# A graph-attention kernel: its two node tables made in one pass, and in two

## The chip, the cores and the metric

The kernel runs on one core of a Trainium2 chip. The core has TensorE (matmuls; PE in the rows, its weight load PEld), VectorE (DVE), ScalarE (ACT), GpSimd (POOL) and SyncE (SP), which here only issues DMAs. Each engine follows its own instruction list in order and waits at semaphores. The metric is device time in microseconds, lower is better. The program is launched once.

## The reference

One layer of a graph network over 12,500 nodes and 200,000 edges sorted by destination, all in float32, 128 features, 8 heads of 16:

```python
h  = layer_norm(x) * ln1_w
xl = h @ lin_l_w.T + lin_l_b          # needed at the source of each edge
xr = h @ lin_r_w.T + lin_r_b          # needed at the destination of each edge
e  = edge_attr @ lin_edge_w.T
z  = leaky_relu(xl[src] + xr[dst] + e, 0.2)
logits = einsum('ehc,hc->eh', z, att)
alpha  = segment_softmax(logits, dst)
attn   = segment_sum(xl[src] * alpha, dst) + attn_bias
x1 = x + attn
x2 = x1 + relu(layer_norm(x1) * ln2_w @ fc_w.T) @ proj_w.T
out = layer_norm(x + x2)
```

## The kernel before

**Opening.** DVE works out from the bounds of the edge blocks which items there are (`tabs`, `item_i`, `minus_base`), with five small matmuls between, scales the weights by the layer-norm weights and clears tiles. The semaphore `tables` ends this.

**Table pass.** The two tables `xl_tab` (float32 rows) and `xr_tab` (each float32 row split into three bfloat16 parts, high, middle, low) are written to HBM for all nodes, in 33 batches of 384 rows (`batches`, L270; three batches for each turn of its loop, so a branch after each third). SP loads a batch of rows into `px` (L320, three buffers). DVE takes mean and variance (L756, L761), ACT makes the reciprocal deviation (L579, L581), DVE normalises into `phn` (L750), PE transposes it three times (L449), ACT copies it out of PSUM (L587), PE multiplies it with the 256 columns of both weights (L455), and DVE adds the bias into `pf` (L767). The left half of `pf` is stored as `xl_tab` (L325). Of the right half ACT makes the high part (L593), POOL subtracts it (L402), ACT makes the middle part (L595), POOL the low one (L404), and SP stores the three (L329). Every step works one or more batches behind the one before it. SP's list has, for each batch b: load b, store the left rows of b-4, store the right rows of b-4. It is in order, so a load waits behind the stores written ahead of it.

**Items.** Then come 112 items, each 1,792 edges (14 columns of 128) against one block of 128 nodes, run by `items` (L242) as a pipeline five deep: work on item w goes on beside that on w-1 to w-4. For each item POOL issues 14 indirect DMAs (L416), each of which fetches 128 rows of `xl_tab` by the source indices in `edg`, into one of four buffers of `gx`. SP loads `edg` and `drow` (L349, L350) and then the edge features `ea` and 128 rows of `xr_tab` (L358, L359). PE adds up z in PSUM (L469 edge features, L471 the gathered rows, L478 the destination rows by one-hot matrices), ACT and DVE do the leaky relu, the logits and the running softmax, and DVE multiplies the gathered rows into the message `msg` (L939). That product is the last reader of `gx`: POOL may fill the buffer of item w only after the message of item w-4:

```python
if not (isinstance(w, int) and w < UN):
    pool.wait_ge(v_msg, done(w, UN))
```

What sets the order around the change is thus each engine's own list, the ring sizes (three for the table pass, four for `gx`) and the semaphores. Nothing reorders the lists.

## Time and profile before

| | |
|---|---|
| time, median of 3 runs | 2441.56 us (2436.87 to 2443.56) |
| span of the profiled execution, first to last instruction | 2437.0 us |
| launch to the end of the opening | 0 to 20.6 us |
| table pass, first statistics to last store issued | 20.6 to 127.1 us |
| first gather to last gather | 134.2 to 2376.3 us |
| after the last gather | 60.7 us |
| POOL over the span | 1832.5 us busy, 75% |

No time of the profiled execution other than its span is recorded; the medians of the runs lie 4.6 us above it, which is taken as what lies around the span. In the page each engine has its busy time, then come 40 slices of 61 us, then the chain of work that ended last, then the costliest groups of instructions. "Idle before" is the time in which an engine did nothing ahead of the instructions of a group, with what ended it. "Issue" there means that it waited for nothing that the profile shows.

### The profile page before, as it was taken

How to read it: one execution, taken by the hardware profiler on the slowest of the kernel's cores; microseconds unless marked ns; L12 is line 12 of the kernel's file. 1: busy time of each engine (PE TensorE's matmuls, PEld its weight loads, DVE VectorE, ACT ScalarE, POOL GpSimd, SP SyncE). 2: the span in 40 equal slices, each digit the busy share in tenths (PEclk: the TensorE clock that was granted, in tenths of full speed). 3: DMA queues.
4: the chain of work that ended last, by engine and by line, in shares of the span. 5: the costliest groups of instructions: out<-in, count | busy, mean ns of one | idle time of the engine just before them, and what ended most of it. 6: DMA issues, size and time to landing. Idle time of an engine off the chain costs nothing.

```text
span 2437.0 us, 62897 instructions
## 1 busy us (share of the span) xinstructions
PE 2015.8 (83%) x20579; PEld 1948.7 (80%) x20579; DVE 1790.6 (73%) x5179; ACT 1400.1 (57%) x3078; POOL 1832.5 (75%) x1644
## 2 busy tenths in 40 slices
PE   4637988888888888888888888888888988888886
PEld 3437888888888888788888788888788888888886
DVE  7927777777768677767777777778777867777775
ACT  3625656565656565656656565656565656565654
POOL 4667777777777777777777777777777777777770
PEclk9968999999989999999999899989898989899997
DMA  4733333333434333333333333333333333333330
GB/s 138 230 119 105 108 109 106 108 108 105 119 95 124 92 118 103 109 102 113 105 106 105 107 105 107 106 107 106 106 106 106 106 107 105 107 106 108 106 104 9
DMA packets 169331, 264.32 MB, mean 108 GB/s; under 512 B 52304, under 2 KB 125392, under 8 KB 169296
## 3 DMA queue, kind: packets, MB, share of 16 engines
q1 hardware_dynamic: 119120, 161.02, 21.3%
q0 software_dynamic: 50176, 102.86, 16.1%
q8 instruction: 18, 0.29, 0.1%
q14 instruction: 17, 0.14, 0.0%
HBM read 240.18 MB, written 23.56 MB: 108 GB/s over the span
## 4 chain that ended last, share of the span: by engine, by line
POOL 41%; issue 22%; PE 19%; DVE 9%; DMA 6%; ACT 2%; SPq 0%; ACTq 0%; POOLq 0%; DVEq 0%
POOL gx L416 40%; PE pag L485 6%; DMA gx<-xl_tab,edg 5%; PE pz L469 4%; PE pz L471 4%; PE pz L478 3%; DVE lg L795 2%; PE pnd L501 1%; DVE msg L939 1%; DMA px<-x_in 1%; ACT zr L607 1%; DVE zl L789 1%; POOL pres L402 0%; DVE mblk L876 0%; DVE accs L885 0%
## 5 line engine op out<-in xcount | busy, mean ns | idle before, releaser
L416 POOL DMA_INDIRECT gx<-xl_tab,edg x1568 | 1764.5, 1125 | 484.8 <-issue 477.5
L469 PE MATMUL pz<-w_e,ea 128*128 128x128 f32 x3136 | 629.9, 303 | 284.0 <-DMA gx<-xl_tab,edg 246.8
L469 PEld LDWEIGHTS pz<-w_e,ea 128*128 128x128 f32 x3136 | 504.9, 212 | 291.8 <-issue 289.3
L648 ACT ACTIVATE m<-m 128x1792 f32<-128x1792 bf16 x112 | 394.6, 3523 | 197.4 <-PE pag L485 195.8
L607 ACT ACTIVATE zr<-pz 128x512 f32<-128x512 f32 x336 | 175.2, 522 | 551.5 <-PE pz L478 549.1
L471 PE MATMUL pz<-gx,ident 128*128 128x128 f32 x2240 | 487.8, 304 | 0.0
L471 PEld LDWEIGHTS pz<-gx,ident 128*128 128x128 f32 x2240 | 393.7, 220 | 0.0
L485 PE MATMUL pag<-msg,m 128*128 128x136 f32 x3136 | 386.7, 281 | 1.7 <-DVE msg L939 1.7
L782 DVE SCALAR_TENSOR_TENSOR zl<-pz,zr 128x512 f32<-128x512 f32 x336 | 198.7, 591 | 256.3 <-ACT zr L607 256.2
L485 PEld LDWEIGHTS pag<-msg,m 128*128 128x128 f32 x3136 | 375.2, 192 | 2.0 <-DVE msg L939 2.0
L478 PE MATMUL pz<-xrw,mt 128*128 128x128 bf16 x4704 | 364.6, 230 | 0.0
L478 PEld LDWEIGHTS pz<-xrw,mt 128*128 128x128 bf16 x4704 | 329.2, 104 | 7.7
L789 DVE TENSOR_TENSOR zl<-zl,att_b 128x512 f32<-128x512 f32 x448 | 273.2, 610 | 0.2
L806 DVE TENSOR_TENSOR_SCAN scan<-runf,pch 112x128 f32<-112x128 f32 x112 | 46.5, 415 | 274.0 <-PE pch L506 274.0
L795 DVE TENSOR_REDUCE lg<-zl 128x64 f32<-128x1024 f32 x224 | 240.3, 1073 | 0.0
L939 DVE TENSOR_TENSOR msg<-gx,msg 128x1792 f32<-128x1792 f32 x112 | 225.2, 2011 | 0.2 <-ACT msg L676 0.2
L658 ACT ACTIVATE mt<-pmt 128x1024 bf16<-128x1024 bf16 x224 | 201.4, 900 | 1.9 <-PE pmt L540 1.9
L501 PE MATMUL pnd<-hnt,w_fc 128*128 128x128 f32 x896 | 138.4, 302 | 1.0 <-ACT hnt L671 1.0
L829 DVE TENSOR_TENSOR m<-dl,node_no 128x1792 bf16<-128x1792 bf16 x112 | 121.5, 1084 | 9.7 <-ACT dl L635 9.7
L550 PE MATMUL pag<-w_pr,hid 128*128 128x128 f32 x896 | 125.2, 283 | 1.2 <-ACT hid L630 0.7
L540 PE MATMUL pmt<-ident,m 128*128 128x128 bf16 x1568 | 115.7, 226 | 12.0 <-DVE m L829 12.0
L501 PEld LDWEIGHTS pnd<-hnt,w_fc 128*128 128x128 f32 x896 | 124.3, 214 | 1.4 <-ACT hnt L671 1.3
(136 smaller groups left out, 2822.7 us busy)
## 6 DMA issues: line engine op xcount, KB each, us to landing
ea<-ea_t_in SPq DMA_DIRECT2D x112, 896.0 KB
gx<-xl_tab,edg POOLq DMA_INDIRECT x1568
xrw<-xr_tab SPq DMA_DIRECT2D x112, 96.0 KB
xr_tab<-pxr SPq DMA_DIRECT2D x33, 288.0 KB, 2.1
xw<-x_in SPq DMA_DIRECT2D x112, 64.0 KB
out_rows<-ob SPq DMA_DIRECT2D x112, 64.0 KB, 1.6
px<-x_in SPq DMA_DIRECT2D x33, 192.0 KB, 2.5
xl_tab<-pf SPq DMA_DIRECT2D x33, 192.0 KB, 2.6
```

Source lines behind the costliest of these rows:

```text
L416: pool.indirect_dma_start(out=gx[:, j, c, :], out_offset=None, in_=xl_tab, in_offset=bass.IndirectOffsetOnAxis(ap=edg[:, j, 0, c:c + 1], a ...
L469: pe.matmul(pz[:, q % 2, k], ea[:, (j - 1) % 2, (c0 + k) * P:(c0 + k + 1) * P], w_e[:], start=k == 0, stop=False)
L471: pe.matmul(pz[:, q % 2, k], ident[:], gx[:, (j - 1) % UN, c0 + k], start=False, stop=False)
L478: ins = pe.matmul(pz[:, q % 2, k], mt[:, (j - 1) % UN, (c0 + k) * P:(c0 + k + 1) * P], xrw[:, (j - 1) % 2, part], start=False, stop=k == n ...
L485: ins = pe.matmul(aggr, m32[:, u, k], msg[:, k * H:(k + 1) * H].rearrange("p a b -> p (a b)"), start=k == 0, stop=k == CH - 1)
L501: ins = pe.matmul(pnd[:, k * P:(k + 1) * P], w_fc[:, k * P:(k + 1) * P], hnt[:], start=k == 0, stop=k == 3)
L607: nc.scalar.activation(zr[:, c0:c0 + n], zl[:, c0:c0 + n] if q in SUMMED else pz[:, q % 2, 0:n], ACT.Relu).then_inc(a_relu, 1)
L648: nc.scalar.activation(m32[:, i], m16[:, (j - 1) % UN].rearrange("p n c -> p c n")[:, 0:CH], ACT.Copy).then_inc(a_m32, 1)
L658: nc.scalar.activation(mt[:, j, c0 * P:(c0 + m) * P], pmt[:, k, 0:m * P], ACT.Copy).then_inc(a_mt, 1)
L789: V.tensor_tensor(zl[:, c0:c0 + n], zl[:, c0:c0 + n], att_b[:].unsqueeze(1).broadcast_to([P, n, D]), ALU.mult).then_inc(v_att, 1)
L795: V.tensor_reduce(lg[:, (j - 1) % 2, c0 * H:(c0 + n) * H], zl[:, c0:c0 + n].rearrange("p c (h k) -> p (c h) k", k=HC), AX.X, ALU.add).then ...
L939: V.tensor_tensor(msg[:, :, 0:HC], gx[:, (j - 2) % UN].rearrange("p c (h k) -> p (c h) k", k=HC), msg[:, :, HC:MS].broadcast_to([P, CH * H ...
```

## The change

The table pass is made twice over the rows. The first pass makes `xl_tab` alone, the second `xr_tab` alone. The mean is no longer taken out of the rows: the weights, already scaled, have the mean over the features taken out of each column once, at the start (a matmul with ones and one DVE instruction), so that the raw rows can be transposed and multiplied and the mean drops out. The reciprocal deviation multiplies the product on its way out of PSUM (`scaled_rows`); it is kept for all batches in `rstd` for the second pass. POOL has no part in the passes: it waits for the stores of `xl_tab` and for the indices, and starts the gathers of the first four items, while the other engines make `xr_tab`. The two subtractions of the split move from POOL to DVE. SP loads the edges of the first four items between the passes. The second pass loads all rows of x again. The lists of the items stay as they are.

```diff
+            def xl_step(b, t, s, lo, hi):
                 if lo <= 0 < hi:
                     if not (isinstance(b, int) and b < UP):
-                        sp.wait_ge(p_hn, b - (UP - 1))
+                        sp.wait_ge(p_tr, b - (UP - 1))
                         alone(sp, sp_passed)
-                    sp.dma_start(px[:, s], xb[bass.ds(t, 1), s].rearrange("a p j d -> (a p) j d")).then_inc(px_loaded[s], 16)
+                        sp.wait_ge(p_bn, b - (UP - 1))
+                        alone(sp, sp_passed)
+                    load_rows(t, s)
+                if lo <= 3 < hi:
+                    k, at = (s - 3) % UP, t + (s - 3) // UP
+                    sp.wait_ge(p_add, b - 2)
+                    alone(sp, sp_passed)
+                    sp.dma_start(xlb[bass.ds(at, 1), k].rearrange("a p j d -> (a p) j d"), pf[:, k]).then_inc(xl_stored[k], 16)
+            def xr_step(b, t, s, lo, hi):
+                if lo <= 0 < hi:
+                    sp.wait_ge(p_tr, b + (BATCHES - (UP - 1)))
+                    alone(sp, sp_passed)
+                    load_rows(t, s)
...
                     sp.wait_ge(p_low, b - 3)
                     alone(sp, sp_passed)
...
+                    sp.dma_start(xrb[bass.ds(at, 1), k].rearrange("a p j k d -> (a p) j k d"), pxr[:, k]).then_inc(xr_stored[k], 16)
...
+            batches(xl_step, sp, 4)
+            sp.wait_ge(tables, 1)
+            for w in range(UN):
+                load_edges(w, w)
+            sp.wait_ge(p_bn, BATCHES)
+            batches(xr_step, sp, 5)
             for s in range(UP):
-                sp.wait_ge(p_stored[s], 32 * (BATCHES // UP))
+                sp.wait_ge(xr_stored[s], 16 * (BATCHES // UP))
...
-            def p_step(b, t, s, lo, hi):
-                if lo <= 2 < hi:
-                    k = (s - 2) % UP
-                    pool.wait_ge(p_hi, b - 1)
-                    nc.gpsimd.tensor_tensor(pres[:, k], pf[:, k, :, D:2 * D], pxr[:, k, :, 0], ALU.subtract).then_inc(p_res, 1)
-                    pool.wait_ge(p_mid, b - 1)
-                    nc.gpsimd.tensor_tensor(pxr[:, k, :, 2], pres[:, k], pxr[:, k, :, 1], ALU.subtract).then_inc(p_low, 1)
-            batches(pool, p_step, 3)
+            nc.gpsimd.iota(node_no[:], pattern=[[1, P], [0, CW]], base=0, channel_multiplier=0,
+                           allow_small_or_imprecise_dtypes=True).then_inc(consts, 1)
             for s in range(UP):
-                pool.wait_ge(p_stored[s], 32 * (BATCHES // UP))
+                pool.wait_ge(xl_stored[s], 16 * (BATCHES // UP))
...
-            pe.wait_ge(consts, 6)
+            pe.wait_ge(consts, 5)
+            pe.wait_ge(scaled, 1)
+            pe.matmul(pz[:, 0, 0:2].rearrange("p t d -> p (t d)"), ones[:], w_lr[:], start=True, stop=True).then_inc(w_summed, 1)
...
+            pe.wait_ge(centred, 1)
+            pe.wait_ge(ptab, 4)
+            def p_step(b, t, s, lo, hi, past, side):
+                if lo <= 0 < hi:
+                    pe.wait_ge(px_loaded[s], (t + past // UP) * 16 + 16)
+                    if not (isinstance(b, int) and b + past < UP):
+                        pe.wait_ge(p_ht, b + (past - (UP - 1)))
+                    for n in range(NB):
+                        ins = pe.transpose(p_bank[s][:, n * P:(n + 1) * P], px[:, s, n], ident[:])
+                    ins.then_inc(p_tr, 1)
                 if lo <= 1 < hi:
                     k = (s - 1) % UP
-                    pe.wait_ge(p_hn, b)
-                    if not (isinstance(b, int) and b < UP + 1):
-                        pe.wait_ge(p_ht, b - UP)
+                    pe.wait_ge(p_ht, b + past)
+                    if not (isinstance(b, int) and b + past < UP + 1):
+                        pe.wait_ge(p_add, b + (past - UP))
                     for n in range(NB):
-                        ins = pe.transpose(p_bank[k][:, n * P:(n + 1) * P], phn[:, k, n], ident[:])
-                    ins.then_inc(p_tr, 1)
-                    pe.wait_ge(p_ht, b)
-                    if not (isinstance(b, int) and b < 2):
-                        pe.wait_ge(p_add, b - 1)
-                    for n in range(NB):
-                        ins = pe.matmul(pz_rows[:, n], pht[:, k, n * P:(n + 1) * P], w_lr[:],
-                                        start=n % 2 == 0, stop=n % 2 == 1 or n == NB - 1)
+                        ins = pe.matmul(p_out[k][:, n], pht[:, k, n * P:(n + 1) * P], w_lr[:, side * D:(side + 1) * D],
+                                        start=n == 0, stop=n == NB - 1)
                     ins.then_inc(p_mm, 1)
-            batches(pe, p_step, 2)
+            batches(lambda *a: p_step(*a, 0, 0), pe, 2)
+            batches(lambda *a: p_step(*a, BATCHES, 1), pe, 2)
+            pe.wait_ge(scaled, 3)
...
+            def flipped(b, s, past):
+                act.wait_ge(p_tr, b + (past + 1))
+                if not (isinstance(b, int) and b + past < UP):
+                    act.wait_ge(p_mm, b + (past - (UP - 1)))
+                nc.scalar.activation(pht[:, s], p_bank[s][:, 0:NB * P], ACT.Copy).then_inc(p_ht, 1)
...
-                    act.wait_ge(p_stats, NB * b + NB)
-                    if not (isinstance(b, int) and b < UP):
-                        act.wait_ge(p_hn, b - (UP - 1))
-                    nc.scalar.activation(plv[:, s], pmv[:, s, :, 1], ACT.Ln, bias=eps_t[:]).then_inc(p_ln, 1)
-                    act.wait_ge(p_ln, b + 1)
-                    nc.scalar.activation(prs[:, s], plv[:, s], ACT.Exp, scale=-0.5).then_inc(p_rstd, 1)
+                    flipped(b, s, 0)
                 if lo <= 1 < hi:
                     k = (s - 1) % UP
-                    act.wait_ge(p_tr, b)
-                    if not (isinstance(b, int) and b < UP + 1):
-                        act.wait_ge(p_mm, b - UP)
-                    nc.scalar.activation(pht[:, k], p_bank[k][:, 0:NB * P], ACT.Copy).then_inc(p_ht, 1)
+                    act.wait_ge(p_stats, NB * b)
+                    nc.scalar.activation(plv[:, k], pmv[:, k, :, 1], ACT.Ln, bias=eps_t[:]).then_inc(p_ln, 1)
+                    act.wait_ge(p_ln, b)
+                    nc.scalar.activation(rstd[:, bass.ds((b - 1) * NB, NB)], plv[:, k], ACT.Exp, scale=-0.5).then_inc(p_rstd, 1)
+            def xr_step(b, t, s, lo, hi):
+                if lo <= 0 < hi:
+                    flipped(b, s, BATCHES)
                 if lo <= 2 < hi:
                     k = (s - 2) % UP
-                    act.wait_ge(p_add, b - 1)
+                    act.wait_ge(p_add, b + (BATCHES - 1))
...
+                        act.wait_ge(xr_stored[k], (t + (s - 2) // UP) * 16)
+                    nc.scalar.activation(pxr[:, k, :, 0], pf[:, k], ACT.Copy).then_inc(p_hi, 1)
+                if lo <= 3 < hi:
+                    k = (s - 3) % UP
+                    act.wait_ge(p_res, b - 2)
                     nc.scalar.activation(pxr[:, k, :, 1], pres[:, k], ACT.Copy).then_inc(p_mid, 1)
-            batches(act, p_step, 3)
+            batches(xl_step, act, 2)
+            act.wait_ge(tables, 1)
+            batches(xr_step, act, 4)
...
+            V.memset(eps_t[:], EPS).then_inc(eps_made, 1)
+            dve.wait_ge(lr_loaded, 16 * 3)
+            V.tensor_scalar(w_lr[:], w_lr[:], ln1[:], None, ALU.mult).then_inc(scaled, 1)
...
+            dve.wait_ge(w_summed, 1)
+            V.scalar_tensor_tensor(w_lr[:], pz[:, 0, 0:2].rearrange("p t d -> p (t d)"), -1.0 / D, w_lr[:],
+                                   ALU.mult, ALU.add).then_inc(centred, 1)
...
-            def p_step(b, t, s, lo, hi):
-                if lo <= 1 < hi:
-                    k = (s - 1) % UP
-                    dve.wait_ge(p_rstd, b)
-                    if not (isinstance(b, int) and b < UP + 1):
-                        dve.wait_ge(p_tr, b - UP)
-                    for n in range(NB):
-                        ins = V.tensor_scalar(phn[:, k, n], px[:, k, n], pmv[:, k, n, 0:1], prs[:, k, n:n + 1],
-                                              ALU.subtract, ALU.mult)
-                    ins.then_inc(p_hn, 1)
+            def scaled_rows(b, s, past, side):
+                k = (s - 2) % UP
+                dve.wait_ge(p_mm, b + (past - 1))
+                for n in range(NB):
+                    ins = V.scalar_tensor_tensor(pf[:, k, n], p_out[k][:, n], rstd[:, bass.ds((b - 2) * NB + n, 1)],
+                                                 b_lr[:, side * D:(side + 1) * D], ALU.mult, ALU.add)
+                ins.then_inc(p_add, 1)
+            def xl_step(b, t, s, lo, hi):
...
+                    if not (isinstance(b, int) and b < UP):
+                        dve.wait_ge(p_ln, b - (UP - 1))
+                        alone(dve, dve_passed)
                     for n in range(NB):
                         V.bn_aggr(pmv[:, s, n], pst[:, s, n]).then_inc(p_stats, 1)
                 if lo <= 2 < hi:
-                    k = (s - 2) % UP
                     if not (isinstance(b, int) and b < UP + 2):
-                        dve.wait_ge(p_stored[k], (t + (s - 2) // UP) * 32)
-                    dve.wait_ge(p_mm, b - 1)
-                    V.tensor_tensor(pf[:, k], pz_rows[:, 0:NB], b_lr[:].unsqueeze(1).broadcast_to([P, NB, 2 * D]),
-                                    ALU.add).then_inc(p_add, 1)
-            batches(dve, p_step, 3)
+                        dve.wait_ge(xl_stored[(s - 2) % UP], (t + (s - 2) // UP) * 16)
+                    dve.wait_ge(p_rstd, b - 1)
+                    scaled_rows(b, s, 0, 0)
+            def xr_step(b, t, s, lo, hi):
+                if lo <= 2 < hi:
+                    if not (isinstance(b, int) and b < UP + 2):
+                        dve.wait_ge(p_hi, b - (UP + 1))
+                    scaled_rows(b, s, BATCHES, 1)
+                if lo <= 3 < hi:
+                    k = (s - 3) % UP
+                    dve.wait_ge(p_hi, b - 2)
+                    if not (isinstance(b, int) and b < UP + 3):
+                        dve.wait_ge(p_mid, b - (UP + 2))
+                    V.tensor_tensor(pres[:, k], pf[:, k], pxr[:, k, :, 0], ALU.subtract).then_inc(p_res, 1)
+                if lo <= 4 < hi:
+                    k = (s - 4) % UP
+                    dve.wait_ge(p_mid, b - 3)
+                    V.tensor_tensor(pxr[:, k, :, 2], pres[:, k], pxr[:, k, :, 1], ALU.subtract).then_inc(p_low, 1)
+            batches(xl_step, dve, 3)
+            for k in range(UP):
+                dve.wait_ge(xl_stored[k], 16 * (BATCHES // UP))
+            batches(xr_step, dve, 5)
```

Two places show how the instruction lists move. The first is SP's list in the loop of the table passes. Ahead of the change one batch reads so (px is the load of rows, the names after "waits" are semaphores: p_hn normalised rows, p_add bias added, p_low low part made):

```order
L320 ISA [waits p_hn]
L320 DMA px<-x_in 128x384
L323 REGISTER_ALU
L325 ISA [waits p_add]
L325 DMA xl_tab<-pf 384x1x128
L329 ISA [waits p_low]
L329 DMA xr_tab<-pxr 128x1152
```

After it, a batch in the loop of the first pass, and one in that of the second:

```order
L320 ISA [waits p_tr,p_bn]
L320 DMA px<-x_in 128x384
L335 ISA [waits p_add]
L335 DMA xl_tab<-pf 128x384
```

```order
L320 ISA [waits p_tr]
L320 DMA px<-x_in 128x384
L345 REGISTER_ALU
L347 ISA [waits p_low]
L347 DMA xr_tab<-pxr 128x1152
```

One load and two stores for each batch have become two loads and two stores over two passes. In both passes a store that waits for DVE's last step on a batch stands ahead of the next load. The waiting store is that of b-3 in the first pass and of b-4 in the second.

The second place is DVE's list. One batch in its loop before:

```order
L750 TENSOR_SCALAR phn<-px,pmv,prs 128x128 [waits p_tr]
L750 TENSOR_SCALAR phn<-px,pmv,prs 128x128 x2
L754 ISA
L756 BN_STATS pst<-px 128x6 [waits px_loaded0]
L756 BN_STATS pst<-px 128x6 x2
L758 REGISTER_ALU
L761 BN_AGGR pmv<-pst 128x2 [waits p_bn]
L761 BN_AGGR pmv<-pst 128x2 x2
L765 ISA
L766 REGISTER_ALU [waits p_stored1]
L767 TENSOR_TENSOR pf<-pz,b_lr 128x768 [waits p_mm]
```

After the change, a batch of the second pass (the first pass has the statistics, L794 and L802, and then the same three L785):

```order
L783 REGISTER_ALU [waits p_hi]
L785 ISA [waits p_mm]
L785 SCALAR_TENSOR_TENSOR pf<-pnd,rstd,b_lr 128x128
L785 ISA
L785 SCALAR_TENSOR_TENSOR pf<-pnd,rstd,b_lr 128x128
L785 ISA
L785 SCALAR_TENSOR_TENSOR pf<-pnd,rstd,b_lr 128x128
L820 TENSOR_TENSOR pres<-pf,pxr 128x384 [waits p_mid,p_hi]
L824 TENSOR_TENSOR pxr<-pres,pxr 128x3x128 [waits p_mid]
```

The normalising instructions are gone, the bias add is split in three for each half, and the two subtractions stand at the end, on the batches one and two behind.

## Rows read from the trace of the kernel before

**Rows 1.** Page: busy us (share of the span) and instructions of each engine.

```profile
PE 2015.8 (83%) x20579; PEld 1948.7 (80%) x20579; DVE 1790.6 (73%) x5179; ACT 1400.1 (57%) x3078; POOL 1832.5 (75%) x1644
```

**Rows 2.** Page: the gather among the costliest groups (busy, mean ns | idle before).

```profile
L416 POOL DMA_INDIRECT gx<-xl_tab,edg x1568 | 1764.5, 1125 | 484.8 <-issue 477.5
```

**Rows 3.** Timeline of POOL (start, us, engine, line [idle before]): gathers 46, 57, last.

```profile
192.60 2.69 POOL L416 DMA_INDIRECT gx<-xl_tab,edg  x1 [0.30 <-issue]
...
209.49 2.70 POOL L416 DMA_INDIRECT gx<-xl_tab,edg  x1 [0.30 <-issue]
...
2375.32 0.95 POOL L416 DMA_INDIRECT gx<-xl_tab,edg  x1 [0.30 <-issue]
```

**Rows 4.** Chain that ended last, 99 to 110 us (start us, us, what).

```profile
99.27 2.33 DMA px<-x_in
101.62 0.06 DVE pst L756
...
102.45 0.33 DVE pmv L761 x3
...
105.93 0.92 POOL pxr L404
...
108.04 2.39 DMA px<-x_in
```

**Rows 5.** What is known of px: the landing of its loads.

```profile
DMA to landing us min/median/max: 2.3/2.5/5.3
```

**Rows 6.** Timeline, 102 to 108 us: PE on one batch, the store before its load.

```profile
105.10 0.47 PEld L449 LDWEIGHTS pch<-ident,phn 128*128 128x128 f32 x3
...
105.31 0.49 PE L449 MATMUL pch<-ident,phn 128*128 128x128 f32 x3
...
106.71 1.56 PE L455 MATMUL pz<-w_lr,pht 128*128 128x256 f32 x6 [0.91 <-ACT pht L587]
```

**Rows 7.** Groups of DVE by shape (count, busy us, mean ns, idle before).

```profile
L789 DVE TENSOR_TENSOR zl<-zl,att_b 128x512 f32<-128x512 f32 x336 | 226.3, 674 | 0.1
L939 DVE TENSOR_TENSOR msg<-gx,msg 128x1792 f32<-128x1792 f32 x112 | 225.2, 2011 | 0.2 <-ACT msg L676 0.2
...
L782 DVE SCALAR_TENSOR_TENSOR zl<-zl,zr 128x512 f32<-128x512 f32 x112 | 76.5, 683 | 0.0
...
L782 DVE SCALAR_TENSOR_TENSOR zl<-pz,zr 128x256 f32<-128x256 f32 x112 | 47.6, 425 | 216.0 <-ACT zr L607 216.0
L789 DVE TENSOR_TENSOR zl<-zl,att_b 128x256 f32<-128x256 f32 x112 | 46.9, 418 | 0.0
```

**Rows 8.** Timeline of DVE: first statistics; third leaky group of item 0; its message.

```profile
20.59 0.68 DVE L756 BATCH_NORM_STATS2 pst<-px 128x6 f32<-128x128 f32 x3
...
165.95 0.42 DVE L782 SCALAR_TENSOR_TENSOR zl<-pz,zr 128x256 f32<-128x256 f32 x1 [1.21 <-ACT zr L607]
...
192.47 2.02 DVE L939 TENSOR_TENSOR msg<-gx,msg 128x1792 f32<-128x1792 f32 x1
```

**Rows 9.** Timeline of SP's queue behind the last table store.

```profile
127.08 0.34 SPq L329 DMA_DIRECT2D xr_tab<-pxr  x1
130.87 0.36 SPq L349 DMA_DIRECT2D edg<-edges_in  x1
...
132.54 0.35 SPq L349 DMA_DIRECT2D edg<-edges_in  x1
...
134.74 0.34 SPq L358 DMA_DIRECT2D ea<-ea_t_in  x1
```

**Rows 10.** The stretch 136 to 140 us (busy by engine, clock, DMA share, GB/s).

```profile
136.00:140.00 4.00, 0.49 (x5) 0.24 (x3) 0.00 (x0) 1.61 (x2) 3.04 (x4) 0.50 0.90 308
```

**Rows 11.** Timeline of PE: the first matmul of items 0 and 1.

```profile
153.70 0.77 PE L469 MATMUL pz<-w_e,ea 128*128 128x128 f32 x2 [17.21 <-issue]
...
173.38 0.76 PE L469 MATMUL pz<-w_e,ea 128*128 128x128 f32 x2 [7.80 <-DMA gx<-xl_tab,edg]
```

**Rows 12.** Waits, 300 to 2380 us (us in total, times, longest).

```profile
PE pz L469 <- DMA gx<-xl_tab,edg: 239.0, 52, 5.4
```

More of the change, by code:

```diff
@@ L109, in gnn_kernel @@
         px = sb("px", [P, UP, NB, D])
+        rstd = sb("rstd", [P, BATCHES * NB])
         pst = sb("pst", [P, UP, NB, 6])
@@ L182, in gnn_kernel @@
         p_bank = (pch, pag, pcy)
-        pz_rows = pz[:].rearrange("p b (t a) d -> p (b t) (a d)", a=2)
+        p_out = [b.rearrange("p (n d) -> p n d", d=D)
+                 for b in (pz[:, 0].rearrange("p t d -> p (t d)"), pz[:, 1].rearrange("p t d -> p (t d)"), pnd[:])]
         bounds_loaded = sem("bounds_loaded")
         w_loaded = sem("w_loaded")
+        lr_loaded = sem("lr_loaded")
         consts = sem("consts")
@@ L198, in gnn_kernel @@
         p_ln = sem("p_ln")
-        p_hn = sem("p_hn")
+        w_summed = sem("w_summed")
+        centred = sem("centred")
+        eps_made = sem("eps_made")
         p_tr = sem("p_tr")
@@ L207, in gnn_kernel @@
         p_low = sem("p_low")
-        p_stored = sems("p_stored", UP)
+        xl_stored = sems("xl_stored", UP)
+        xr_stored = sems("xr_stored", UP)
         idx_loaded = sems("idx_loaded", UN)
@@ L237, in gnn_kernel @@
         v_pen2 = sem("v_pen2")
-        LOADS = 9
+        LOADS = 6
         PEEL = 2 * UN
@@ L268, in in_slot, with batches @@
             return r * (per * UN // slots) + ((j - back) // slots + 1) * per
-        def batches(eng, body, depth):
+        def batches(body, eng, depth):
             for b in range(2 * UP):
@@ L321, in p_step @@
+            def xr_step(b, t, s, lo, hi):
[3 more added lines that the diff above has]
+                    load_rows(t, s)
                 if lo <= 4 < hi:
                     k, at = (s - 4) % UP, t + (s - 4) // UP
-                    sp.wait_ge(p_add, b - 3)
-                    alone(sp, sp_passed)
-                    sp.dma_start(xlb[bass.ds(at, 1), k].rearrange("a p j d -> (a p) j d"),
-                                 pf[:, k, :, 0:D]).then_inc(p_stored[k], 16)
@@ L327, in p_step, with load_edges @@
                     sp.wait_ge(p_low, b - 3)
                     alone(sp, sp_passed)
-                    sp.dma_start(xrb[bass.ds(at, 1), k].rearrange("a p j k d -> (a p) j k d"),
-                                 pxr[:, k]).then_inc(p_stored[k], 16)
-            batches(sp, p_step, 5)
+                    sp.dma_start(xrb[bass.ds(at, 1), k].rearrange("a p j k d -> (a p) j k d"), pxr[:, k]).then_inc(xr_stored[k], 16)
+            def load_edges(w, j):
+                g = sp.value_load(item_i[0:1, 0, bass.ds(w, 1)], min_val=0, max_val=G - 1)
+                sp.dma_start(edg[:, j], edges[:, bass.ds(g, 1)].rearrange("p a k c -> p (a k) c")).then_inc(idx_loaded[j], 16)
+                sp.dma_start(drow[0:CH * H, j, :], dst_row[bass.ds(g, 1)].rearrange("a c e -> (a c) e")).then_inc(idx_loaded[j], 16)
@@ L347, in step @@
                         alone(sp, sp_passed)
-                    g = sp.value_load(item_i[0:1, 0, bass.ds(w, 1)], min_val=0, max_val=G - 1)
-                    sp.dma_start(edg[:, j], edges[:, bass.ds(g, 1)].rearrange("p a k c -> p (a k) c")).then_inc(idx_loaded[j], 16)
-                    sp.dma_start(drow[0:CH * H, j, :], dst_row[bass.ds(g, 1)].rearrange("a c e -> (a c) e")).then_inc(idx_loaded[j], 16)
+                        load_edges(w, j)
                 if lo <= 1 < hi:
@@ L387, in _ @@
                            allow_small_or_imprecise_dtypes=True).then_inc(consts, 1)
-            nc.gpsimd.iota(node_no[:], pattern=[[1, P], [0, CW]], base=0, channel_multiplier=0,
-                           allow_small_or_imprecise_dtypes=True).then_inc(consts, 1)
-            pool.wait_ge(consts, 4)
+            pool.wait_ge(consts, 3)
             nc.gpsimd.affine_select(out=tri[:], in_=ones[:], compare_op=ALU.is_ge, fill=0.0, base=0,
@@ L722, in _ @@
             dve.wait_ge(tab_ps, 5)
[L724 removed]
+            V.tensor_copy(bnd_f[:, 5:6], pch[:, 0:1]).then_inc(ptab, 1)
+            dve.wait_ge(ptab, 4)
             link(V.tensor_scalar(cnt_f[:, 0, :], iota_w[:, 0:P], float(UN), bnd_f[:, 5:6], ALU.mult, ALU.is_lt))
@@ L729, in _ @@
             dve.wait_ge(w_loaded, 16 * LOADS)
-            V.tensor_scalar(w_lr[:], w_lr[:], ln1[:], None, ALU.mult).then_inc(scaled, 1)
             V.tensor_scalar(w_fc[:], w_fc[:], ln2[:], None, ALU.mult).then_inc(scaled, 1)
+            dve.wait_ge(consts, 6)
             V.tensor_copy(ident16[:], ident[:]).then_inc(scaled, 1)
```

31 lines of the change are left out of this document (11 added, 20 removed).

## The prediction

> **What bounds the kernel now.** I read the page first. PE is busy 83%, DVE 73%, POOL 75% [rows 1], so no engine is named by its share. The gather group says more: 1568 gathers, 1764.5 us busy, 477.5 us idle before them, all "issue", that is without a wait for anybody [rows 2]. POOL goes from one gather to the next from the first item to the last. From gather 57 (item 4's first, at 209.49 us) to the last at 2375.32 us it takes 2165.8 us for 1511 steps, 1.433 us each, 20.1 us per item of 14 [rows 3]. After the last one starts, 61.7 us are left to the end of the span (2437.0). PE on the other hand waited 239.0 us for gathered rows, in 52 waits [rows 12]: the arithmetic is quicker than the gathers by some 2 us per item. So the span is: start of gather 57, plus 2165.8, plus 61.7. A table pass that ends earlier or later moves the end only by what it does to gather 57, and that gather needs two things: the 56 before it, and the message of item 0, which frees its buffer. Before the change that message was done at 192.47 + 2.02 = 194.5 us [rows 8], 15 us ahead of the gather: POOL's own queue decided. This slack of 15 us is what the second pass can use up.
>
> Next, what sets the pace of the table pass. In the chain, one load of px ends at 101.60 us; statistics at 101.62, DVE's aggregation over at 102.78, ACT and POOL follow, the low part ends at 106.85, and only then, behind its store, the next px load that matters is issued, at 108.04 [rows 4]. Three batches, 8.77 us, 2.92 us each. It is thus a ring of latencies closed by SP's order: a load is issued behind a store that waits for the last step on an older batch. The load's own round trip in it is 2.33 to 2.39 us [rows 4], median 2.5 [rows 5]. The changed lists keep this kind of ring, and I price both passes by it.
>
> **First pass.** From the landing of px(b) to the end of the statistics' aggregation are 1.16 us [rows 4]. Then come three scaled adds of 128 columns. The trace has no such form. By the shapes with 256 and 512 columns (0.425 and 0.683) one of 128 costs 0.29 [rows 7], and three instructions of this width issued in a row overlap (the three first statistics take 0.68 together [rows 8]), so I take 0.7; from below 0.4 (width alone, 3 x 0.13), from above 1.3 (3 x 0.425). That makes 1.9 for DVE on a batch. The end of DVE's batch b releases store b-2, and behind it stands load b+2: 0.95 us from the release to the load's issue (1.19 in the chain, where the loop's branch lies between, once in three batches; I take off some 0.35 for the other two) and 2.35 for the landing, 3.3. Two batches take 1.9 + 3.3 = 5.2, so 2.6 us each, against 2.92 before. Taking out the normalising, half the matmul and POOL's work thus gives back 0.3 us per batch: the round trip stays. 33 x 2.6 = 86 us.
>
> **The opening.** DVE now waits for three weight loads before the bounds, then scales and centres, and POOL's long iota leaves the front. These roughly cancel; I keep 20 us for the first statistics against 20.6 [rows 8], with 18.5 and 22 as bounds. Last xl store: 106 us.
>
> **Between.** SP issues edges for four items, 132.54 - 130.87 = 1.67 us each [rows 9], 6.7 in all, before the first load of the second pass; with the issue of the store and the landing 9.7 us. The second pass starts at 116 us. The gathers start near 109 us instead of 134, and their first 56 are through by about 190. That is worth nothing by itself: they could start anywhere up to 190 us and still be ready, by the next step.
>
> **Second pass.** PE transposes batch b on landing: 105.10 to 105.80, 0.7 us, then multiplies b-1 by 128 columns, half of the 1.56 for 256, 0.8 [rows 6]; 1.5 together. DVE then scales b-1 (0.7), subtracts for b-2 and for b-3. A subtraction of 384 columns lies between 0.418 and 0.674 [rows 7], 0.55, two of them 1.0 with their overlap; bounds 0.85 and 1.35. The last one releases store b-3, behind which stands load b+2: 3.3 again. Two batches: 1.5 + 0.7 + 1.0 + 3.3 = 6.5, so 3.25 us each, 107 us for 33. The last xr store is issued at 116 + 107 = 223 us, against 127.08 now [rows 9]. The second reading of x costs no engine time, but its round trips lie in this ring. Gathers run beside it: the loads may land later than 2.35; 2.3 is the lowest and 5.3 the highest seen [rows 5], with the median 2.5 under a table pass, so I keep 2.35 and hold 3.3 as upper bound (+0.5 per batch, +16 us).
>
> **From the table to the message.** Only now can ea and the destination rows of item 0 be loaded. Today item 0's edges are issued 3.79 us after the last store. The 1.67 us per item hold an index load of some 0.8 and two DMA issues of some 0.45, so 3.0 of the 3.79 stay. From item 1's edges to ea are 2.2 us (134.74 less 132.54), less those two issues 1.3 for ea's two index loads [rows 9]: ea is issued at +4.4. Its 1 MB took until about 140 at 308 GB/s [rows 9, 10], so with the completion it lands 6 us on. Item 0 starts on PE at +10.4. Item 1 can follow 13.2 us later: the third leaky group of item 0 ends at 166.4, and PE began at 153.70 [rows 8, 11]. From item 1's first matmul at 173.38 to the end of item 0's message at 194.5 are 21.1 us [rows 8, 11]. Sum 44.7: message at 223 + 44.7 = 268 us. POOL, idle since about 190, starts gather 57 there, 58 us later than today's 209.5. All 108 further items follow.
>
> **Catching up.** For a few items the arithmetic then runs at its own pace on rows that lie ready, and its DVE work delays POOL more often (gather 46, beside the message, takes 2.69 instead of 0.95 [rows 3]): gathers 46 to 57 took 16.9 us, 1.54 each. Three items at 1.4 us more: 4, taken as 3.
>
> Sum against the profiled span: 2437.0 + 58 + 3 = 2498. The medians lie 4.6 us above it: 2502.6, so 2503 us, 2.5% slower. With all lower bounds (adds, subtractions, opening) the last store comes at 209 and the time at 2489; with all upper ones, the late landings among them, at 267 and 2547. They won't all come together: I take half of the upper side, 2525, as the end of the forecast's own range.
>
> **A page of the skill.** Gather 46 took 2.69 us beside a message of 2.02, while that message keeps to 2.011 in the mean of 112 [rows 3, 7]: here DVE delays POOL and not the other way round. The Trainium skill, "SBUF — State Buffer", section "Who interferes with whom", says that a DVE instruction with two SBUF inputs contends with a GpSimd instruction that reads SBUF; by that rule the two subtractions, which move to DVE beside running gathers, could be held up. The message has two such inputs too and does not show it. This is the first rival.
>
> **Rivals.** (1) Gathers and second pass hold each other up. Were each of two subtractions held for a gather's 0.95 us [rows 3] three times in four, the ring of two batches grows by 1.4, over the some 23 batches that run beside gathers 16 us; late landings come to the same. 2519 us. Against it: the steady message.
> (2) Not slower: the round trip falls off the path. If loads come early enough for DVE's own pace, the passes take 1.9 and 1.7 us per batch, and the last xr store comes at 20 + 63 + 10 + 56 = 149, the message at 194 us; gather 57 is then 16 us earlier than today, and 2437 - 16 + 3 + 4.6 gives 2429 us. It decides from a last store before 165 us, a sum of both paces under 4.1 where I have 5.85. For it: in the chain DVE's statistics follow the landing at once, and its list gets shorter. Against it: SP's order, and the same rows 4, where the landing is what DVE waits for. The most that earlier gathers could give is the 25 us by which they start earlier, 2417.
> (3) Half hidden: if SP gets from release to landing in 2.5 instead of 3.3, the paces are 2.2 and 2.85, the last store is at 196, and the time 2476.
> (4) The change doesn't overlap as said: the gathers start late for want of edges. Nothing changes unless they start after 190, so no time of its own.
>
> **Chances.** Forecast 0.64 (2489 to 2525); (1) 0.13; (3) 0.11; (2) 0.12, of which 0.04 lands within 0.3%, about 7 us, which is what a measurement of this kernel can tell from no change. Faster 0.08, same 0.04, slower 0.88. The range 2467 to 2530 leaves (2) and a worse (1) out.
>
> **What would show it.** In the changed profile: px loads two batches apart in the chain in both passes, at 2.6 and 3.25 us per batch; the last xl store near 106, the last xr store near 223; first gather near 109; between gathers 56 and 57 one wait of some 75 us for the message (`msg`, v_msg) and none like it later; gathers at 1.43 us each again; 61.7 us behind the last. I am wrong if POOL shows no wait there, if the second pass ends before 165 us, or if item 0's message follows the last store much sooner than 45 us.

## The result, and the profile after

The changed kernel takes 2522.2 us (median of 4 runs, 2517.30 to 2523.32), the kernel before 2440.43 (4 runs on the same chip). The ratio is 1.0331 with an interval of 1.0317 to 1.0346: slower by 3.3%. The forecast was 2503, with a range of 2467 to 2530. The profiled execution is the fastest of the four: 2517.30 us, with a span of 2515.5. So 1.8 us lie around the span here, and the rest of the distance to the median is the spread of the runs.

The page of the changed kernel, engines, gathers and what belongs to the passes (columns as in [rows 1, 2]):

```profile
PE 2065.6 (82%) x20878; PEld 1997.9 (79%) x20878; DVE 1818.2 (72%) x5312; ACT 1412.8 (56%) x3111; POOL 1770.0 (70%) x1578
...
L434 POOL DMA_INDIRECT gx<-xl_tab,edg x1568 | 1764.1, 1125 | 686.3 <-issue 477.2
...
px<-x_in SPq DMA_DIRECT2D x66, 192.0 KB, 2.4
```

The gathers are as busy as before, 1764.1 against 1764.5 us, and between them lie the same 477 us of "issue" [rows 2]. What is new is one wait of 99.70 us, seen in POOL's timeline:

```profile
115.96 1.14 POOL L434 DMA_INDIRECT gx<-xl_tab,edg  x1 [109.34 <-DMA drow<-dst_row_in]
...
187.18 0.94 POOL L434 DMA_INDIRECT gx<-xl_tab,edg  x1 [0.30 <-issue]
287.82 0.94 POOL L434 DMA_INDIRECT gx<-xl_tab,edg  x1 [99.70 <-DVE msg L998]
...
2456.08 0.94 POOL L434 DMA_INDIRECT gx<-xl_tab,edg  x1 [0.30 <-issue]
```

The first gather starts 18 us earlier than before, and gather 57 starts 78 us later than in [rows 3], after that wait for the message of item 0. From gather 57 to the end of the span there are 2227.7 us, before 2437.0 - 209.49 = 2227.5. The whole loss of 78.5 us in the span lies ahead of gather 57, and the question is only why the message of item 0 comes so late. Its parts are in the timeline of SP's queue, and then of DVE:

```profile
105.90 5.14 SPq L335 DMA_DIRECT2D xl_tab<-pf  x4
112.07 0.35 SPq L352 DMA_DIRECT2D edg<-edges_in  x1
...
118.38 5.23 SPq L320 DMA_DIRECT2D px<-x_in  x5
...
234.81 0.34 SPq L320 DMA_DIRECT2D px<-x_in  x1
238.59 7.77 SPq L347 DMA_DIRECT2D xr_tab<-pxr  x5
250.19 0.35 SPq L384 DMA_DIRECT2D ea<-ea_t_in  x1
```

```profile
285.01 2.01 DVE L998 TENSOR_TENSOR msg<-gx,msg 128x1792 f32<-128x1792 f32 x1
```

A row "x4" or "x5" spans several issues; its last one starts 0.35 before its end. So the last `xl_tab` store is issued at 110.7 us, the second pass's first load at 118.38, the last `xr_tab` store at 246.0 (before: 127.08 [rows 9]), and the message is done at 287.0.

How the second pass turns over, once the gathers are through, in the timeline of all engines:

```profile
211.64 0.90 PE L468 MATMUL pag<-ident,px 128*128 128x128 f32 x3 [2.46 <-DMA px<-x_in]
212.07 0.34 SPq L320 DMA_DIRECT2D px<-x_in  x1
...
214.44 0.90 PE L468 MATMUL pcy<-ident,px 128*128 128x128 f32 x3 [0.62 <-DMA px<-x_in]
...
215.13 1.49 PE L476 MATMUL pz<-w_lr,pht 128*128 128x128 f32 x6
...
216.79 0.87 DVE L785 SCALAR_TENSOR_TENSOR pf<-pz,rstd,b_lr 128x128 f32<-128x128 f32 x3 [1.02 <-PE pz L476]
...
217.57 0.55 DVE L820 TENSOR_TENSOR pres<-pf,pxr 128x384 f32<-128x384 f32 x1
218.04 0.55 DVE L824 TENSOR_TENSOR pxr<-pres,pxr 128x384 bf16<-128x384 f32 x1
...
218.85 0.35 SPq L347 DMA_DIRECT2D xr_tab<-pxr  x1
219.53 0.34 SPq L320 DMA_DIRECT2D px<-x_in  x1
```

This is the ring of the forecast, step by step. A load issued at 212.07 is transposed from 214.44, DVE ends at 218.59, the store follows, and the next load but one is issued at 219.53: 7.46 us for two batches. No engine is near its limit in it: from 190 to 230 us PE, the busiest, works 22.52 of 40 us.

### The profile page after: what moved, and what is told of

The parts are those of the page before. It is cut to its first block, busy times and chain, and to the rows that moved or that the text cites. A ratio compares the mean times of both kernels' runs of the same rounds, so it can differ in the third digit from the quotient of the medians.

```text
span 2515.5 us, 64259 instructions
## 1 busy us (share of the span) xinstructions
PE 2065.6 (82%) x20878; PEld 1997.9 (79%) x20878; DVE 1818.2 (72%) x5312; ACT 1412.8 (56%) x3111; POOL 1770.0 (70%) x1578
## 4 chain that ended last, share of the span: by engine, by line
POOL 34%; issue 22%; PE 20%; DVE 13%; DMA 8%; ACT 2%; SPq 1%; DVEq 0%; POOLq 0%; ACTq 0%
POOL gx L434 34%; PE pag L508 6%; DMA gx<-xl_tab,edg 5%; PE pz L492 4%; DVE lg L854 4%; PE pz L494 4%; DMA px<-x_in 3%; PE pz L501 2%; DVE msg L998 1%; PE pnd L524 1%; DVE zl L848 1%; DVE pf L785 1%; ACT zr L639 1%; PE pz L476 1%; ACT m L680 1%
## 5 line engine op out<-in xcount | busy, mean ns | idle before, releaser
L434 POOL DMA_INDIRECT gx<-xl_tab,edg x1568 | 1764.1, 1125 | 686.3 <-issue 477.2
L841 DVE SCALAR_TENSOR_TENSOR zl<-pz,zr 128x512 f32<-128x512 f32 x336 | 198.4, 590 | 243.4 <-ACT zr L639 243.2
```

The source lines that it names most:

```text
L434: pool.indirect_dma_start(out=gx[:, j, c, :], out_offset=None, in_=xl_tab, in_offset=bass.IndirectOffsetOnAxis(ap=edg[:, j, 0, c:c + 1], a ...
```

## The experiments

"After" is the changed kernel, "before" the one before it. Each experiment is an edit of one of them. In the first four the kernel before took 2437.74 us (7 runs), in the last three 2438.95 (19 runs). The changed kernel's own runs were taken beside yet others (before: 2440.43), so a difference against it is given by the spans of the profiled executions.

### Is it SP's order? The changed kernel with each table store one batch later

```diff
-                if lo <= 3 < hi:
-                    k, at = (s - 3) % UP, t + (s - 3) // UP
-                    sp.wait_ge(p_add, b - 2)
+                if lo <= 4 < hi:
+                    k, at = (s - 4) % UP, t + (s - 4) // UP
+                    sp.wait_ge(p_add, b - 3)
```

and the same for the store of `xr_tab` (that of b-5 in place of b-4).

> The changed kernel with each store one batch further back in SP's list (xl store of b-4, xr store of b-5), so that a load no longer stands behind the store of the batch that DVE has just finished; nothing else moves. Ring theory (a load waits for DVE's last step through the store ahead of it): the ring spreads over three batches. First pass falls from 2.7 to DVE's own 2.0 us per batch, second from 3.8 to about (2.3 PE + 1.9 DVE + 3.2 release and landing)/3 = 2.5, 2.7 beside gathers; last xr store near 246 - 23 - 38 = 185 us, gather 57 some 60 us earlier, time about 2460 us. Rival (the engines' own work or the DMA engines' load sets the pace): both paces stay within 0.1 us and the time at 2522. Half of either: 2490.

Measured: 2462.7 us (2461.53 to 2470.27), ratio 1.0108 (1.0083 to 1.0132).

```profile
97.83 6.54 SPq L320 DMA_DIRECT2D px<-x_in  x6
...
181.22 8.66 SPq L347 DMA_DIRECT2D xr_tab<-pxr  x6
...
231.86 0.94 POOL L434 DMA_INDIRECT gx<-xl_tab,edg  x1 [63.59 <-DVE msg L998]
```

The rows are SP's issues and POOL's gather 57. No instruction is taken away, and the time is near the 2460 us expected. By the medians 59.5 us are gone; by the profiled spans (2515.5 and 2459.8) it is 55.7 us of the 78.5 lost, some 70%. The second pass starts 20.6 us earlier (118.38 to 97.83); its last store comes 56.5 us earlier (246.0 to 189.5), and gather 57 with it, by 56.0. In the first pass the statistics ran at 2.69 us per batch (21.4 to 107.4 us, 32 steps), and now at 2.04 (21.4 to 86.8). That a load waits behind a store of a batch too young is shown to be the largest single cost found in the two passes. The clock rose with the faster pace (0.69 from 130 to 180 us, against 0.59 in the changed kernel), so a part of the gain may come by way of the clock; that part was not separated.

### What does the second pass cost? No second pass

`batches(xr_step, ...)` is taken out on all engines and the items read an `xr_tab` of zeros that is given as an input, so half the table work is left out.

> The changed kernel without its second pass: the destination table is an input filled with zeros, so half of the table work is left out; first pass, early gathers and items are as they are. Theory (the whole loss is the wait of gather 57 for item 0's message, which hangs on the last xr store by about 42 us): item 0 starts once its rows have landed, its message is done by about 175 us, gather 57 follows gather 56 at about 188 us, 99 us earlier than in the changed kernel and 21 earlier than before the change; time 2522 - 99 = 2423 us, 0.7% under the kernel before. Rival (the gathers are slowed for the whole run by something else in the change, such as another address pattern or clock): 2440 or more, and gathers after the 57th at more than 1.44 us each.

Measured: 2420.3 us (2419.89 to 2423.57), ratio 0.9927 (0.9907 to 0.9947).

```profile
174.27 2.01 DVE L990 TENSOR_TENSOR msg<-gx,msg 128x1792 f32<-128x1792 f32 x1
...
190.49 0.94 POOL L429 DMA_INDIRECT gx<-xl_tab,edg  x1 [0.30 <-issue]
191.74 1.19 POOL L429 DMA_INDIRECT gx<-xl_tab,edg  x1 [0.30 <-issue]
```

In the timeline of DVE and POOL, gathers 56 and 57 follow each other without a wait, since the message is done at 176.3 us, 15 us ahead of gather 57. The second pass thus costs 97 us by the profiled spans (2515.5 and 2418.6; 102 by the medians), and the rest of the change is worth 17.4 us against before. This is the most that early gathers give, as long as the first pass is what it is.

### Do gathers and second pass hold each other up? All gathers behind both passes

```diff
             for s in range(UP):
                 pool.wait_ge(xl_stored[s], 16 * (BATCHES // UP))
+            for s in range(UP):
+                pool.wait_ge(xr_stored[s], 16 * (BATCHES // UP))
```

> The changed kernel, with POOL waiting for the xr stores too before its first gather, so that the second pass runs with no gathers beside it. If gathers slow the loads' landing (2.6 to 3.2 us in the chain against 2.35): the second pass takes 3.8 us per batch from its start instead of 4.07 beside gathers, last xr store near 241 instead of 246. If not: 4.07 and 246 stay. If DVE is held up by gathers, its three subtractions and adds shorten too, which neither row so far shows. The gathers then start near 244 and gather 57 comes near 317, time about 2550 us by either.

Measured: 2546.74 us (one run). The pass, from its first load's issue to the last store's, takes 119.32 to 241.8, 122.5 us, against 127.6 with gathers beside it. They cost the pass 5 us, not the 16 of rival 1 (one execution of each kernel). The rows of the changed kernel name how. Its loads land in 2.5 to 4.1 us (median 2.9) until 190 us, while gathers run, and in 2.2 to 2.5 (median 2.4) after that; without gathers beside the pass they land in 2.3 to 2.9 (median 2.4). The subtractions, on the other hand, don't wait for anybody:

```profile
L820 DVE TENSOR_TENSOR pres<-pf,pxr x33: 545/547/558, 126.3 to 244.2; 128x384 f32<-128x384 f32 x33
```

```profile
L822 DVE TENSOR_TENSOR pres<-pf,pxr x33: 544/547/559, 127.7 to 240.1; 128x384 f32<-128x384 f32 x33
```

Each row gives the shortest, the middle and the longest in ns, first for the changed kernel, then for this run. The 33 subtractions, 17 of them issued while gathers run, agree within 13 ns, and are as long without gathers. So DVE's part of rival 1 is refuted, and what is left of it is the late landing. Read the other way, the overlap is worth something even so: without it gather 57 starts at 320.73, and the profiled span is 29.5 us longer (2545.0 against 2515.5).

### Is it the clock? Twelve more transposes for each batch of the second pass

A table of the stretches (us, busy PE, PEld, DVE, ACT and POOL with counts, granted clock, DMA share, GB/s), the changed kernel:

```profile
130.00:180.00 50.00, 25.44 (x108) 22.05 (x108) 21.91 (x61) 15.74 (x36) 38.42 (x39) 0.59 0.57 174
190.00:230.00 40.00, 22.52 (x96) 19.43 (x95) 19.06 (x54) 14.05 (x33) 0.00 (x0) 0.54 0.39 128
```

In the second pass PE is granted 0.59 and 0.54 of its 2.4 GHz, so mostly its lower level of 1.2; in the table pass of before it was 1.00:

```profile
40.00:90.00 50.00, 31.55 (x152) 24.00 (x151) 46.49 (x168) 30.86 (x85) 31.32 (x34) 1.00 0.74 232
```

I had taken PE's terms from there. The experiment adds work that nobody needs:

```diff
                     ins.then_inc(p_mm, 1)
+                    if past:
+                        for _ in range(12):
+                            pe.transpose(pmt[:, 0, 0:P], ident16[:], ident16[:])
```

> The changed kernel with 12 extra bf16 transposes of a constant on PE behind the matmuls of each batch of the second pass, into a PSUM bank that nothing else uses there; their result is not read. Theory (half the clock, 0.50 granted, is why PE's part of the ring is 2.2 us instead of 1.5): the clock rises towards 1.0, PE's transposes and matmuls take 1.5 us, the pace falls by some 0.35 us per batch, last xr store 12 us earlier, time about 2510 us. Rival (the extra work only lengthens PE's list): clock below 0.7 and the time at 2522 to 2540.

Measured: 2513.01 us (2511.2 to 2519.02), ratio to before 1.0312 (1.0289 to 1.0335). Stretches, and the ring:

```profile
130.00:180.00 50.00, 28.04 (x270) 25.70 (x269) 24.01 (x67) 16.82 (x39) 38.18 (x39) 0.90 0.58 180
190.00:230.00 40.00, 22.74 (x253) 20.48 (x252) 21.63 (x61) 15.75 (x36) 0.00 (x0) 0.99 0.44 146
```

```profile
211.91 0.34 SPq L320 DMA_DIRECT2D px<-x_in  x1
...
214.37 0.54 PE L468 MATMUL pch<-ident,px 128*128 128x128 f32 x3 [1.79 <-DMA px<-x_in]
214.75 0.83 PE L476 MATMUL pnd<-w_lr,pht 128*128 128x128 f32 x6
...
215.75 0.87 DVE L788 SCALAR_TENSOR_TENSOR pf<-pnd,rstd,b_lr 128x128 f32<-128x128 f32 x3 [1.87 <-PE pnd L476]
...
218.48 0.34 SPq L320 DMA_DIRECT2D px<-x_in  x1
```

The clock rises to 0.90 and 0.99. PE's two steps take 1.21 us from 214.37 on, against 2.18 in the changed kernel, and the ring falls from 7.46 to 6.57 us for two batches, about by what PE gives (0.97). The pass takes 119.6 us in place of 127.6 (118.94 to 238.6), 0.24 us less per batch where 0.35 was expected. The last store comes 7.4 us earlier where 12 were expected, and the message 6.6. The intervals of the two ratios overlap; what shows the effect are the spans of the pass, one execution each. Giving the clock back is worth 8 us of the pass.

### One pass, with the late store

The two findings suggest the opposite kernel: one pass, so x is read once, the weights centred and the raw rows transposed as in the change. POOL keeps the subtractions, with the low part a batch later, and has no gathers to start early. The product uses two sets of PSUM banks by turns, the first edges are loaded ahead of the last stores' completion, and SP stores the right rows of b-5:

```diff
                 if lo <= 0 < hi:
-                        sp.wait_ge(p_hn, b - (UP - 1))
+                        sp.wait_ge(p_tr, b - (UP - 1))
+                        sp.wait_ge(p_bn, b - (UP - 1))
...
-                    sp.wait_ge(p_low, b - 3)
+                if lo <= 5 < hi:
+                    k, at = (s - 5) % UP, t + (s - 5) // UP
+                    sp.wait_ge(p_low, b - 4)
...
-                    if not (isinstance(b, int) and b < 2):
-                        pe.wait_ge(p_add, b - 1)
+                    if not (isinstance(b, int) and b < 3):
+                        pe.wait_ge(p_add, b - 2)
-                        ins = pe.matmul(pz_rows[:, n], pht[:, k, n * P:(n + 1) * P], w_lr[:],
+                        ins = pe.matmul(p_out[1 - q][n], pht[:, k, n * P:(n + 1) * P], w_lr[:],
```

> One pass again, but with the change's arithmetic: raw rows transposed, weights centred, the reciprocal deviation multiplied in on the way out of PSUM (three instructions of 256 columns), two sets of PSUM banks for the products by turns, POOL's low part one batch later than its subtraction, and each xr store five batches behind its load so that no load stands behind a fresh result; the edges of four items are loaded before the wait for the last stores. Ring theory: with the ring spread out DVE's own work sets the pace, statistics and aggregation 1.25 and three scaled adds 1.1, together 2.4 us per batch against 2.93; last xr store near 21.4 + 79 + 8 = 109 us, first gather near 113 instead of 134, no wait at gather 57, time 21 us under the kernel before: 2417 us. Rival (a single pass is limited by the DMA engines, 73% busy before, or by POOL and ACT): pace 2.9, time 2438.

Measured: 2417.12 us (2415.75 to 2420.54), ratio 0.991 (0.9894 to 0.9927). This is faster than both kernels: by 0.9% than before, and by 103 us than the change (profiled spans, 2412.7 and 2515.5). Its stretch from 40 to 90 us, and POOL's timeline:

```profile
40.00:90.00 50.00, 38.38 (x181) 26.89 (x180) 42.82 (x180) 37.11 (x100) 36.13 (x40) 1.00 0.88 275
```

```profile
112.82 1.52 POOL L438 DMA_INDIRECT gx<-xl_tab,edg  x1 [4.87 <-DMA drow<-dst_row_in]
...
187.00 2.69 POOL L438 DMA_INDIRECT gx<-xl_tab,edg  x1 [0.30 <-issue]
190.00 0.95 POOL L438 DMA_INDIRECT gx<-xl_tab,edg  x1 [0.30 <-issue]
```

The pace is 2.39 us per batch (statistics from 21.4 to 97.8 us). The first gather starts 21 us earlier than before, and gather 57, at 190.00, 19.5 us earlier. The median gains 21.8.

The same kernel with the store of b-4, as before, for the order alone:

```diff
-                if lo <= 5 < hi:
-                    k, at = (s - 5) % UP, t + (s - 5) // UP
-                    sp.wait_ge(p_low, b - 4)
+                if lo <= 4 < hi:
+                    sp.wait_ge(p_low, b - 3)
```

> The one-pass kernel with the xr store of b-4 straight behind the xl store of b-4, in the order of the kernel before; all else as in the one-pass kernel. Ring theory: load b+1 stands behind the store that waits for the low part of b-4, and landing, DVE, ACT, POOL and the way back add up over three batches to some 8.7 us as before: 2.9 us per batch and about 2433 us; the gain of the arithmetic is then hidden by the order. Rival (the arithmetic itself gave the gain): as the one-pass kernel, 2417.

Measured: 2439.6 us (2437.53 to 2442.14, 10 runs), ratio 0.9999 (0.9989 to 1.0008). The whole gain is gone; I had expected 2433 us, and that a quarter of it would stay. The chain has a px load again, behind the low part and its store:

```profile
94.89 0.92 POOL pxr L421
...
96.02 0.36 SPq L341
...
96.77 2.40 DMA px<-x_in
99.17 0.02 issue
99.19 0.06 DVE pst L778
```

The pace is 3.15 us per batch (21.4 to 122.2), the granted clock 0.93 and the DMA share 0.63 in 40 to 90 us. One line of SP's list is thus worth 22.5 us here. Which of the one-pass kernel's other edits (the arithmetic, the order of ACT's and POOL's lists, the banks, the early edges) the gain also needs was not separated.

### The late store in the kernel before, alone

```diff
-                    sp.wait_ge(p_low, b - 3)
+                if lo <= 5 < hi:
+                    k, at = (s - 5) % UP, t + (s - 5) // UP
+                    sp.wait_ge(p_low, b - 4)
```

The two kinds of stores get a semaphore each, and to stay free of races DVE's bias add also waits for POOL's and ACT's reading of the old `pf` (`p_res`, `p_hi`).

> The kernel before with nothing but the xr store moved one batch further back in SP's list. Its DVE has 2.85 us of work per batch in 2.93, so with the ring loosened only some 0.05 to 0.1 us per batch are to be had: first gather 2 to 3 us earlier, time 2435, the same within what can be told. Rival (SP's order alone holds the old pass up, as it does the new ones): 2.5 us per batch, 14 us less.

Measured: 2444.33 us (2438.59 to 2446.94, 10 runs), ratio 1.0014 (1.0004 to 1.0024). No gain, where 3 to 4 us were expected and 14 by the rival; the interval even lies just above 1, and the first gather comes at 139.13 us, 5 us later than before. The chain from 40 to 110 us, by line, of before and then of this kernel:

```profile
by line: DMA px<-x_in 24.5%; issue 15.4%; POOL pres L402 10.7%; POOL pxr L404 7.9%; DVE pst L756 6.3%; ACT pxr L593 6.1%; ACT pxr L595 4.7%; DVE phn L750 4.4%; ACT pht L587 4.0%; DVE pmv L761 3.7%; SPq L329 3.6%; ACT plv L579 3.5%; DVE pf L
```

```profile
by line: issue 19.6%; DVE phn L755 15.4%; POOL pres L406 13.7%; DVE pst L761 9.4%; ACT pxr L598 7.4%; PE pz L460 7.4%; ACT pht L592 6.8%; DVE pf L774 5.9%; ACT plv L584 5.5%; DVE pmv L766 4.3%; ACT prs L586 1.3%; PE pcy L454 0.9%; ACT pxr L
```

The load is out of the chain, and yet the pace is 3.15 us per batch (20.6 to 121.5) against 3.0. So the order of before was not the only ring of that length: another one, through DVE's normalising, PE's product, ACT and POOL, is as long, and the granted clock was lower, 0.95 against 1.00. The waits from 40 to 110 us (us in total, times, longest), of before and then of this kernel, name a place that both have:

```profile
ACT pxr L595 <- POOL pres L402: 26.0, 24, 1.1
```

```profile
ACT pxr L600 <- POOL pres L406: 24.2, 23, 1.1
```

ACT makes the high part, stands until POOL has subtracted it, makes the middle part, and only then goes on to the next batch. In the 70 us of before it is busy 43.39 and in this wait 26.0, together 69.4: ACT's list has no time left at 2.9 us per batch, whatever SP does. In the one-pass kernel the middle part in ACT's list is that of an earlier batch, and from 40 to 90 us this wait is 3.6 us. No run changed ACT's list alone, so this is read from the rows and not shown by an experiment; nor is it known what the added waits of the bias add cost. What the runs show is that the same move is worth 56 us in the changed kernel, 22.5 in the one-pass kernel and nothing here.

## Why the prediction was right, and where it missed

**What bounds it** held. The span is the start of gather 57 plus a constant: the constant came out at 2227.7 us against 2227.5. POOL waited once, for `msg`, and never like that again. PE's wait for gathered rows from 300 us to the end is 243.2 us in 52 waits, against 239.0 in 52 [rows 12].

**First pass.** 2.6 us per batch was forecast, 2.69 measured, and it is the ring that was named. The last store came at 110.7 and not 106: of the 4.7 us some 3 are the pace and 1.4 the opening. The three adds, 0.87 us where 0.7 was taken, account for this pace: 0.17 for two batches is 2.8 us over 33 (an estimate).

**The opening** was 21.4 us, not 20, inside the bounds. By the rows the scaling of the weights does it, in the timeline of POOL and DVE:

```profile
2.01 4.60 POOL L421 IOTA node_no<- 128x1792 bf16 x1
...
5.25 1.50 DVE L723 TENSOR_SCALAR w_lr<-w_lr,ln 128x256 f32<-128x256 f32 x1 [4.32 <-DMA b_lr<-blr_in]
```

Before, the same scaling stood at 16.95 us, alone, and took 0.35. It has moved beside POOL's long iota, and ends 0.14 us behind it. The Trainium skill, "SBUF — State Buffer", section "Who interferes with whom", says that `tensor_scalar` can, in a two-port mode, take the ports that DVE shares with GpSimd, and that whoever comes first then blocks the other for a whole instruction. The trace fits, with 1.50 against 0.35 us; no experiment moved the iota away.

**Between the passes** 9.7 us were forecast, and from 110.7 to the first landing at 120.9 (118.38 and 2.48) there are 10.2.

**Second pass: the term that was mis-sized.** 3.25 us per batch were forecast, and from the landing at 120.9 to the last store at 246.0 it was 3.79. With the late start this puts the last store 23 us behind the 223 forecast. The shares:

| part of the 23 us | us | by what |
|---|---|---|
| late start of the pass (120.9, not 116) | 5 | rows above |
| PE 2.18 us, not 1.5, for two batches | 11 | estimate: 0.68 for two batches, 33 batches |
| later landings beside gathers | 5 | shown: pass with and without gathers |
| three adds 0.87 us, not 0.7 | 3 | estimate: 0.17 for two batches, 33 batches |
| rest | -1 | open |

The failed step is the sentence that takes 1.5 us for PE "for two batches" out of rows at full clock [rows 6]. It measured 2.18, and 1.21 where the clock was given back, so the lower clock is why the term is long, and at the clock of before 1.5 would have been 0.3 too much. The 0.97 us between the two would be 16 us over 33 batches, and the run with the extra transposes gained 8; why not more is open. In the kernel before PE was busy 31.55 of 50 us in the table pass at clock 1.00; in the second pass it is busy 22.52 of 40 us at 0.54, and waits for one load after the other. The Trainium skill, "TensorE: Matmul & The Clock Gate", section "Part 1: The HAM clock gate", puts it so: "the default state is throttled, and activity releases the throttle". The run with the extra transposes agrees, from 0.54 to 0.99. The late landings were named and priced (3.3 us at the most), with 2.35 as the value taken; 2.9 was the median beside gathers. The subtractions were right to 0.02 us: the two take 1.02 together.

**From the last store to the message** 41.0 us against 44.7 forecast. `ea` was issued 4.2 us behind the last store, where 4.4 was forecast; the sum of the stretches behind it was 3.5 us too long, of which 0.5 is a slip: the "13.2 us" to item 1 is 12.7 by its rows (166.4 less 153.70). **Catching up** was priced at 3 us and is 0.2: between gather 57 and the last one it costs 2.4, and the tail gives back 2.2. These two terms err the other way and hide a part of the miss. With both of them right the sum would have been some 2496 us and not 2503, 26 us under the measured time and not 19: so much of the closeness is luck.

**Rivals.** (1) was right in its sum, 2519 us, and wrong in its cause: the gathers took 5 us, not 16, and by the loads, not by DVE. (2) fell, since the px load is in the chain of both passes. (3) fell too in this kernel: from release to landing it is 0.94 + 2.37 = 3.3 us, as taken. (4) is true in its first half: the first gather came at 115.96 us and not near 109, and what it waited for last was the load of `drow`, which comes with the first edges. It cost nothing, as was said, since the 56 gathers were through at 188 us, long before the message. The remark under (2), that early gathers give 25 us at the most, is borne out by the run without a second pass: 17.4.

## What to carry to other kernels

Splitting a pass in two to start its consumer early pays only if the consumer's first deadline isn't set by what the second part delays: find the first wait that both halves must be ready for, and time that one. Where a queue in order holds a load behind a store, move the store one batch back before anything else is restructured, but look for a second ring of the same length first, for then the move alone gives nothing. An engine whose busy time and whose wait for one releaser add up to the whole stretch is a sign of such a ring. And a duration for PE is taken from a stretch whose granted clock is the one that the changed kernel will have there.

## What the runs showed of the hardware

- PE's granted clock fell to 0.54 to 0.59 in a pass where PE waited for each load, and rose to 0.90 to 0.99 with 12 extra transposes for each batch; the time of its three transposes went from 0.90 to 0.54 us.
- Loads of 192 KB landed in 2.9 us (median) beside running gathers and in 2.4 without.
- The table pass of the one-pass kernel reached a DMA share of 0.88 at 275 GB/s (before: 0.74 at 232) while DVE was busy 42.8 of 50 us.
- The 33 subtractions of two SBUF operands on DVE took 0.545 to 0.558 us with gathers beside 17 of them, and 0.544 to 0.559 with none; a scaling by a column beside an iota took 1.50 instead of 0.35.
